# Swin block with a 3x3 depthwise convolution: narrow variances, roots spread by small matmuls, float32r centring, softmax division behind the value product, new orders

**Profiler page.** The page is one execution under the profiler, slowest core; times in us unless marked ns, Lnnn a source line. Parts: engine busy times, 40 slices in busy tenths (PEclk is TensorE's granted clock), DMA queues, the critical chain, the costliest instruction groups (busy, mean ns, idle before and its releaser), DMA issues.

```text
span 507.1 us, 15863 instructions; the slowest of 8 cores (505.3 to 507.1 us)
## 1 busy us (share of the span) xinstructions
PE 480.4 (95%) x6888; PEld 356.6 (70%) x6888; DVE 463.1 (91%) x715; ACT 457.0 (90%) x750; POOL 312.3 (62%) x208
## 2 busy tenths in 40 slices
PE   7767899999999999999999999999999999999886
PEld 6555677777777777777777777777777777777653
DVE  7899999999999999999999999999999999986621
ACT  3335999999999999999999999999999999999974
POOL 4136677767766676667766676667666676665530
PEclk9695999999999999999999999999999999999999
DMA  4300010111110010111110110111110110000000
GB/s 102 107 24 23 2 44 23 39 40 40 39 40 24 32 44 22 40 40 38 40 38 22 36 44 22 38 40 40 39 40 19 38 43 2 19 19 17 17 17 33
DMA packets 10500, 17.54 MB, mean 35 GB/s; under 512 B 1803, under 2 KB 6078, under 8 KB 10430
## 3 DMA queue, kind: packets, MB, share of 16 engines
q1 hardware_dynamic: 10430, 16.52, 11.0%
HBM read 10.01 MB, written 6.43 MB: 32 GB/s over the span
## 4 chain that ended last, share of the span: by engine, by line
PE 58%; DVE 18%; ACT 14%; POOL 4%; issue 4%; DMA 0%; POOLq 0%; DVEq 0%; ACTq 0%
PE ps_all L927 5%; DVE acc L662 5%; ACT L540 5%; PE ps_all L975 5%; PE ps_all L981 4%; PE ps_all L893 4%; ACT prob_t L491 3%; PE ps_all L906 3%; PE ps_all L902 3%; PE ps_all L1029 3%; PE ps_all L985 3%; PE ps_all L989 3%; PE ps_all L1040 3%; ACT prob_t L485 3%; PE ps_all L1033 3%
## 5 line engine op out<-in xcount | busy, mean ns | idle before, releaser
L662 DVE SCALAR_TENSOR_TENSOR acc<-x_in,columns_sb,acc 128x392 f32<-128x392 f32 (+1 forms) x192 | 134.7, 702 | 1.5
L362 POOL TENSOR_TENSOR prob<-soft,inv_den 128x784 f32<-128x784 f32 x32 | 56.7, 1771 | 75.6 <-DVE inv_den L748 75.6
L346 POOL TENSOR_TENSOR y_r<-y,y_r 128x392 fp32r<-128x392 f32 x32 | 33.4, 1045 | 74.7 <-ACT y_r L448 74.7
L893 PEld LDWEIGHTS ps_all<-late_sb,prob 113*128 113x128 f32 x512 | 53.5, 144 | 19.8 <-issue 6.6
L893 PE MATMUL ps_all<-late_sb,prob 113*128 113x113 f32 x512 | 63.4, 268 | 3.1 <-POOL prob L367 1.8
L367 POOL TENSOR_TENSOR prob<-soft,inv_den 128x784 f32<-128x784 f32 x32 | 55.4, 1730 | 13.8 <-DVE inv_den L758 13.8
L350 POOL TENSOR_TENSOR soft<-soft,neg_max 128x784 f32<-128x784 f32 x32 | 57.9, 1809 | 4.3 <-DVE neg_max L732 4.1
L727 DVE TENSOR_TENSOR soft<-ps_all,table 128x1568 f32<-128x1568 f32 x32 | 57.3, 1790 | 1.9 <-PE ps_all L883 1.8
L355 POOL TENSOR_TENSOR soft<-soft,neg_max 128x784 f32<-128x784 f32 x32 | 57.8, 1807 | 0.0
L372 POOL TENSOR_TENSOR z_r<-z,z_r 128x392 fp32r<-128x392 f32 x32 | 42.3, 1322 | 10.6 <-ACT z_r L513 10.6
L543 ACT ACT_TABLE_LOAD x32 | 41.1, 1283 | 0.6
(11 more groups left out here) (147 smaller groups left out, 1329.6 us busy)
## 6 DMA issues: line engine op xcount, KB each, us to landing
x_in<-in_x SPq DMA_DIRECT2D x28, 261.0 KB, 2.8
out_y<-y_out SPq DMA_DIRECT2D x32, 196.0 KB, 1.9
x_in<-in_x SPq DMA_DIRECT2D x4, 319.0 KB, 2.9
late_sb<-in_late SPq DMA_DIRECT2D x1, 640.0 KB, 5.8
qkv_centre_sb<-in_qkv_centre SPq DMA_DIRECT2D x1, 256.0 KB, 4.7
wmask<-in_win_mask SPq DMA_DIRECT2D x1, 196.0 KB, 5.9
bias_q<-rel_rows SPq DMA_DIRECT2D x7, 10.7 KB
bias_q<-bias_q SPq DMA_DIRECT2D x1, 75.0 KB
```

The costliest lines, as they stand in the source:

```text
L362: pool.tensor_tensor(prob[:, n % 2, 0 * ROWS_H:1 * ROWS_H, 0:N], half_of_soft(n, 0), per_row(inv_den, 0), ALU.mult).then_inc(prob_ready[0], 1)
L662: return dve.scalar_tensor_tensor(out=sums, in0=src(dy, dx), scalar=scale, in1=sums, op0=ALU.mult, op1=ALU.add)
L893: ins = pe.transpose(to[:, p * 128:p * 128 + QUERIES], prob[0:QUERIES, n % 2, m:m + 2, :].rearrange("q e k -> q (e k)"), ident[0:QUERIES, ...
```

**Timings so far.**

- time, median of 3 runs: 508.75 us (508.57 to 508.76)
- profiled execution: 508.88 us, span of its slowest core 507.1 us
- busy, share of the span: PE 95%, DVE 91%, ACT 90%, POOL 62%, PEld 70%
- chain that ended last: PE 58%, DVE 18%, ACT 14%, POOL 4%, issue 4%

**Computes.**

```python
x = depthwise_conv3x3(x, kernel with centre 0) + x        # 32 x 56 x 56 x 128, float32
y = layernorm(x) * w + b; y = roll(y, (-3, -3))
q, k, v = split(windows_7x7(y) @ qkv_w.T)                 # 64 windows of 49 tokens, 8 heads of 16
a = softmax(q @ k.T * scale + relative_bias + shift_mask)
x = x + roll(unwindow(a @ v @ proj_w.T + proj_b), (3, 3))
z = layernorm(x) * w + b
return x + gelu(z @ fc1_w.T + fc1_b) @ fc2_w.T + fc2_b    # hidden width 512
```

**Patch.**

- Centring: the centring matrix is also folded into the q, k, v and fc1 weights in advance, so the layer norm multiplies x itself (not the centred x) by the root. The centred x is only squared. It is made from two float32r products of a rounded x (new on ScalarE) and its remainder (new on GpSimd).
- Variance: four matmuls of 98 columns put the four quarters of a strip on 32 partitions each; logarithm and root work on 98 columns; eight small matmuls spread the root over the partitions again in four banks.
- Softmax: the exponentials go straight to `prob`, and GpSimd no longer divides. VectorE inverts and transposes the sums, they go through a buffer in memory (`rows_d`) and come back spread over partitions, and VectorE multiplies the value product by them (before, ScalarE copied it).
- More buffers, another use of the PSUM banks, and a new order on every engine with operations of ten different ages; the large weights load before the second strip.

```diff
+            def put_d(n):
+                sp.wait_ge(inv_turned, n + 1)
+                sp.dma_start(bass.AP(tensor=rows_d.tensor, offset=n % ROWS_D * 32 * C, ap=[[32, 4], [C, 32], [1, 32]]), inv_across[:, n % INVS, :]).then_inc(inv_stored[n % ROWS_D], 16)
+            def get_d(n):
+                landed(sp, inv_stored, n)
+                sp.dma_start(inv_wide[:, n % INVS], bass.AP(tensor=rows_d.tensor, offset=n % ROWS_D * 32 * C,
+                                                            ap=[[PAIRS * C, HEADS], [0, HD], [1, PAIRS * C]])).then_inc(inv_in[n % INVS], 16)
...
# GpSimd
+            def lowx_1(n):
+                pool.wait_ge(x0_hi, n + 1)
+                pool.tensor_tensor(x0_r[:, n % XRS, 1, :], strip_x0(n), x0_r[:, n % XRS, 0, :].bitcast(F32), ALU.subtract).then_inc(x0_lo, 1)
...
-            def probabilities_0(n):
...
-                pool.tensor_tensor(prob[:, n % 2, 0 * ROWS_H:1 * ROWS_H, 0:N], half_of_soft(n, 0),
-                                   per_row(inv_den, 0), ALU.mult).then_inc(prob_ready[0], 1)
...
+                on(shift_0, t - 18)
+                on(shift_1, t - 18)
+                on(low_1, t - 16)
+                on(low_2, t - 21)
+                on(lowx_1, t - 14)
+                on(lowx_2, t - 19)
...
# ScalarE
+            def highx_1(n):
+                act.wait_ge(conv_done, n + 1)
+                act.activation(x0_r[:, n % XRS, 0, :], strip_x0(n), ACT.Copy).then_inc(x0_hi, 1)
...
-                act.activation(lnv1[:], ps("variance_1"), ACT.Ln, bias=eps[:]).then_inc(lnv1_ready, 1)
+                act.activation(lnv1[:, n % SQS, :], bank("variance_1", n)[:, 0:CHUNK], ACT.Ln, bias=eps[:]).then_inc(lnv1_ready, 1)
...
-                act.activation(half_of_soft(n, 0), half_of_soft(n, 0), ACT.Exp).then_inc(exp_ready[0], 1)
+                act.activation(half_of_prob(n, 0), half_of_soft(n, 0), ACT.Exp).then_inc(exp_ready[0], 1)
...
# VectorE
-                dve.tensor_tensor(by_window(y[:]), windows(ps("centre_1")), windows(rstd1[:]), ALU.mult).then_inc(y_ready, 1)
+                dve.wait_ge(rstd1_mm, n + 1)
+                for e in range(2):
+                    ins = dve.tensor_tensor(every_other(by_window(y[:, n % YS, :]), e), every_other(windows(strip_x0(n)), e),
+                                            four_banks("spread_1", n)[:, :, e * N:(e + 1) * N].rearrange("p w (r j) -> p w r j", r=WS), ALU.mult)
...
+            def inverses(n):
                 dve.wait_ge(den_sum[1], n + 1)
...
+            def inv_t(n):
+                dve.wait_ge(den_ready, n + 1)
+                dve.transpose(inv_across[:, n % INVS, :], inv_den[:, n % INVS, :]).then_inc(inv_turned, 1)
+
+            def attention(n):
+                landed(dve, inv_in, n)
+                dve.wait_ge(pv_mm, n + 1)
+                dve.tensor_tensor(windows(attn[:, n % ATTNS, :]), by_window(ps("prob_by_v", n)),
+                                  inv_wide[:, n % INVS].rearrange("c p (e q) -> c (p e) q", e=2)[:, :, 0:N]
+                                  .rearrange("c w (r j) -> c w r j", r=WS), ALU.mult).then_inc(attn_ready, 1)
...
+                dve.tensor_tensor(z[:, n % ZS, :].rearrange("p (g t) -> p g t", g=4), x1[:, n % X1S, :].rearrange("p (g t) -> p g t", g=4),
+                                  four_banks("spread_2", n)[:, :, 0:CHUNK], ALU.mult).then_inc(z_ready, 1)
...
+                on(tap_6, t - 14)
+                on(sums_1, t - 18)
+                on(tap_7, t - 14)
+                on(inverses, t - 18)
+                on(attention, t - 19)
+                on(add_table, t - 17)
+                on(inv_t, t - 18)
+                on(residual_1, t - 19)
+                on(tap_2, t - 13)
+                on(tap_0, t - 12)
+                on(maxima_0, t - 17)
+                on(tap_3, t - 13)
+                on(residual_2, t - 22)
+                on(normalise_1, t - 15)
+                on(maxima_1, t - 17)
+                on(tap_4, t - 13)
+                on(normalise_2, t - 20)
+                on(copy_v_odd, t - 16)
+                on(sums_0, t - 17)
+                on(tap_5, t - 13)
+                on(tap_1, t - 12)
...
# TensorE
+                pe.matmul(ps("centre_1", n), centre_r[:], x0_r[:, n % XRS, 0, :], start=True, stop=False)
+                pe.wait_ge(x0_lo, n + 1)
+                pe.matmul(ps("centre_1", n), centre_r[:], x0_r[:, n % XRS, 1, :], start=False, stop=True).then_inc(xc1_mm, 1)
...
-                pe.matmul(ps("variance_1"), mean_w[:], sq1[:], start=True, stop=True).then_inc(var1_mm, 1)
...
+                for j in range(4):
+                    ins = pe.matmul(bank("variance_1", n)[32 * j:32 * j + 32, 0:CHUNK], mean_w[:, 0:32],
+                                    pair_of_windows(sq1[:, n % SQS, :], j), start=True, stop=True, tile_position=(0, 32 * j))
+                ins.then_inc(var1_mm, 1)
+
+            def spread_1(n):
...
+                pe.wait_ge(root1_ready, n + 1)
+                after(pe, biased, n - 1)
+                after(pe, pt_ready[1], n - 2)
+                for e in range(2):
+                    for j in range(4):
+                        ins = pe.matmul(four_banks("spread_1", n)[64 * e:64 * e + 64, j, 0:CHUNK],
+                                        ident[32 * j:32 * j + 32, 32 * j:32 * j + 1].broadcast_to([32, 64]),
+                                        root1[32 * j:32 * j + 32, n % SQS, :], start=True, stop=True)
+                ins.then_inc(rstd1_mm, 1)
```

More of the change, by code:

```diff
@@ L36 @@
 HALO_ROWS = SIDE + 4
-IN, X0S, VS, SOFTS, X1S, GELUS = 3, 4, 4, 2, 2, 1
-TAPS = [(dy, dx) for dy in range(3) for dx in range(3) if (dy, dx) != (1, 1)]
-BANK = {"centre_1": 4, "variance_1": 1, "product_q": 2, "product_k": 0, "product_v": 5, "transposes_0": 6,
-        "transposes_1": 4, "prob_by_v": 0, "projection": 6, "centre_2": 3, "variance_2": 7, "fc1_0": 6,
-        "fc1_1": 4, "fc1_2": 7, "fc1_3": 7, "fc2": 5}
+IN = 5
+X0S = 7
+VS = 4
+SOFTS = 2
+X1S = 4
+GELUS = 2
+ACCS = 3
+SQS = 2
+RSTDS = 2
+YS = 2
+QS = 2
+PROBS = 2
+INVS = 2
+ATTNS = 2
+ZS = 2
+OUTS = 2
+ROWS_D = 2
+PTS = 1
+XRS = 2
+LATE = 7
+TAPS = [(dy, dx) for dy in range(3) for dx in range(3) if (dy, dx) != (1, 1)]
+BANK = {"spread_1": (0,), "spread_2": (0,), "centre_1": (4,), "variance_1": (5,),
+        "product_v": (6,), "product_q": (2,), "product_k": (5,), "scores": (1,),
+        "transposes_0": (5,), "transposes_1": (1,), "prob_by_v": (0,), "projection": (0,),
+        "centre_2": (3,), "variance_2": (6,), "fc1_0": (6,), "fc1_1": (5,),
+        "fc1_2": (4,), "fc1_3": (3,), "fc2": (7,)}
 COLUMNS = (("taps", 9), ("proj_b", 1), ("norm1_w", 1), ("norm1_b", 1), ("norm2_w", 1), ("norm2_b", 1),
@@ L52, with build @@
 N_PAIRS = N_SCALARS + CPB_HID + REL * REL
-def build(nc, x, columns, pairs, qkv_centre, win_mask, late, rel_rows, out):
+def build(nc, x, columns, pairs, qkv_centre, win_mask, late, rel_rows, rows_d, out):
     with ExitStack() as ctx:
@@ new lines, in build @@
+        sq2 = sb("sq2", [C, SQS, TOK])
+        lnv2 = sb("lnv2", [C, SQS, CHUNK])
+        root2 = sb("root2", [C, SQS, CHUNK])
+        z = sb("z", [C, ZS, TOK])
+        z_r = sb("z_r", [C, ZS, 2, TOK], F32R)
+        gelu = sb("gelu", [C, GELUS, HB, TOK])
+        y_out = sb("y_out", [C, OUTS, TOK])
+        early = soft[:, 0].rearrange("p g t -> p (g t)")
+        feat = early[0:2, 0:6 * REL * REL].rearrange("p (n k) -> p n k", n=6)
+        hidden = soft[:, 1].rearrange("p g t -> p (g t)")[:, 0:2 * REL * REL].rearrange("p (n k) -> p n k", n=2)
@@ L148, in build, with ps, two_banks, four_banks @@
+        def ps(name, n):
+            return bank(name, n)[:, 0:TOK]
+        def two_banks(name, n):
+            b = BANK[name][n % len(BANK[name])]
+            return ps_all[:, b:b + 2, :]
+        def four_banks(name, n):
+            b = BANK[name][n % len(BANK[name])]
+            return ps_all[:, b:b + GROUPS, :]
         pairs_in = sem("pairs_in")
@@ L173, in build @@
         wqk_lo = sem("wqk_lo")
+        wqk_ready = sem("wqk_ready")
+        wfc1_ready = sem("wfc1_ready")
+        folded = sem("folded")
+        centre_ready = sem("centre_ready")
         v_weights = sem("v_weights")
@@ L177, in build @@
         x_loaded = [sem(f"x_loaded{n}") for n in range(IN)]
-        y_stored = [sem(f"y_stored{n}") for n in range(2)]
-        tap_done = [sem(f"tap_done{n}") for n in range(len(TAPS) - 1)]
+        y_stored = [sem(f"y_stored{n}") for n in range(OUTS)]
+        inv_stored = [sem(f"inv_stored{n}") for n in range(ROWS_D)]
+        inv_in = [sem(f"inv_in{n}") for n in range(INVS)]
+        tap_done = [sem(f"tap_done{n}") for n in range(7)]
         conv_done = sem("conv_done")
-        y_ready = sem("y_ready")
@@ L184, in build @@
[L184 to L208, removed]
+        x0_hi = sem("x0_hi")
@@ L211, in build @@
+        x0_lo = sem("x0_lo")
+        xc1_mm = sem("xc1_mm")
+        sq1_ready = sem("sq1_ready")
+        var1_mm = sem("var1_mm")
+        lnv1_ready = sem("lnv1_ready")
```

(198 more changed lines are left out.)

441 lines of the change are left out of this document (167 added, 274 removed).

**Predicted.** The prediction took VectorE to bound the kernel at about 14.2 us a strip: 508.75 us, less roughly 2 us over 32 strips, plus 6 us for the deeper pipeline, gave about 512 us, with a range of 492 to 530 us.

**After the run.** Change in run time: +7.9%.

The change makes the kernel slower: 548.98 us (median of 4 runs, 548.79 to 549.14) against 508.75 us, a ratio of 1.0791 with a 95% interval of 1.0773 to 1.081. The profiled execution took 548.79 us, and the span of its slowest core is 547.0 us. In some executions the cores of one die show a lower granted clock and take longer; all times here are medians of the other, fast ones (two of the five executions in “Both together”, at 548.91 and 549.72 us, are left out).

A forecast was written before the change was run, and what follows sets the result against it.

The forecast's parts named there:

- the tap of 1.18 us: VectorE, kernel before: a tap takes 0.5 to 0.6 us, but 1.18 us while GpSimd works beside it.
- VectorE as the engine that sets the strip: Steady strips: VectorE gets fuller and sets about 14.2 us a strip; TensorE about 1.0 and ScalarE about 0.6 us less.
- VectorE's waits, 0.5 us a strip to be won back: VectorE, steady strips: waits of roughly 0.5 us a strip that the other engines' slack can remove.
- Added work, 0.48 us: VectorE, each strip: attention product about 0.48, second normalise and transpose about 0.15, merged reciprocals 0.16 back: 0.48 us more.
- The merged reciprocals: VectorE, each strip: merging them gives 0.16 us back.
- Contention unchanged: VectorE's taps beside GpSimd: reordered taps run before GpSimd starts, two new GpSimd operations run beside others; contention taken as unchanged.
- the new subtractions for x that the forecast feared: GpSimd gains two subtractions of 1.0 to 1.4 us, which run beside other taps.
- The ends, 6 us: Pipeline ends: ten steps from first tap to output instead of six; 6 us more counted.
- its bound of 11 us: Pipeline ends: three more steps without taps at 13.4 us, three tap-only at about 4.5: at most 11 us more.
- The other side, a strip of 13.6 us near 494 us: Reordered taps mostly miss GpSimd's work; a strip takes 13.6 us, the kernel ends near 494 us; chance of faster 0.41.

The follow-up runs named there:

- Both together: The changed kernel with GpSimd's two low subtractions cut to 8 columns and no division, transpose or transfers, the copy on ScalarE: 500.35 us, ratio 0.9843.

**Why the prediction was wrong.**

The measured cause: VectorE sets the length of a strip, and the change made a strip 0.9 us longer (14.25 to 15.15 us; 14.31 to 15.31 in the mean), while everything it saved was saved on engines that were then no longer the fullest. VectorE got 0.66 us more work of its own, and its eight convolution taps, slowed by GpSimd before and after, together took 0.26 us more. What they lose to GpSimd is now in one place: the last tap waits for about 1.5 us. It reads two operands from SBUF, and the new orders put it exactly beside two GpSimd subtractions that do the same. With only this tap moved three places back in VectorE's order and a rounding two places back in ScalarE's, and nothing left out, the kernel took 523.9 us instead of 549.0. With the two subtractions cut to 8 of 392 columns it took 504.7 us. The kernel before (508.75 us) makes them in full and loses time to them too, and was not run with them cut, so these two numbers don't compare like with like.

The kernel before shows the same wait, and the forecast misread it. It took the tap of 1.18 us as one slowed by GpSimd's subtraction of the maxima, which starts at 250.47 us. But GpSimd's operation ahead of that one, the low half of y (L346), was already running when this tap began:

```profile
249.48 1.03 POOL L346 TENSOR_TENSOR y_r<-y,y_r 128x392 fp32r<-128x392 f32 x1 [2.07 <-ACT y_r L448]
251.73 0.98 DVE L662 SCALAR_TENSOR_TENSOR acc<-x_in,columns_sb,acc 128x392 f32<-128x392 f32 x1
```

The tap of 1.18 us lasted from 249.75 to 250.93 us, 0.42 us beyond the end of the low half (250.51). It is the next tap, the second line, that waits for the subtraction of the maxima: it ends at 252.71 us, again 0.42 us beyond (252.29). So the low subtraction that stops the last tap after the change already stopped a tap before it. The steps of the forecast one by one:

- **VectorE as the engine that sets the strip: right.** After the change it is busy for 94.26 of 95 us, TensorE for 84.19, ScalarE for 83.03. TensorE's busy time in a strip fell by about 0.7 us and ScalarE's by about 0.7 (estimates from the busy times of these stretches and the length of a strip), where 1.0 and 0.6 were forecast; both were worth nothing.
- **VectorE's waits, 0.5 us a strip to be won back: wrong.** This is the step that turned the forecast for the steady strips round. In the kernel before, one more VectorE operation of 0.47 us in each strip cost 0.33 us a strip (518.4 us in all), so only about 0.14 us was free. The profile before had shown it: VectorE was busy for 93.93 of 95 us, so its waits for other engines were 0.16 us a strip at most.
- **Added work, 0.48 us: too small, 0.66 us.** Counted from start to start, all that VectorE does apart from taps went from 8.56 to 9.22 us. The attention product takes 0.48 and the transpose 0.12 us, as thought; normalising from the spread roots and its small waits for TensorE added about 0.3, and shorter waits elsewhere took some back. The merged reciprocals, from which 0.16 us was hoped, gave nothing: the one takes 0.37 us from its start to the next, the two took 0.16 each. With transpose and product gone (ScalarE copying instead), the kernel took 527.7 us, 21.3 less, of which part was a shorter wait of the tap.
- **Contention unchanged: near in size, wrong in kind.** The eight taps of a strip took 5.69 us before and 5.95 after. Before, the excess was spread over several taps. After the change, the taps behind the maxima do escape, as forecast, and the seven other taps run at 0.53 to 0.54 us from start to start. But the last one takes 2.2 instead of 0.75 us, and not because of the new subtractions for x that the forecast feared; it is the old ones, for y and z, in a new place.
- **TensorE's clock: not in the forecast.** In the steady part of the kernel after, VectorE waits three times for TensorE between two images, 2.25, 1.62 and 1.59 us, right after the granted clock was low (0.79 in the 8 us around the second wait), and these are 5.5 of the 26.9 us of the steady strips. In the kernel before the clock is 1.00 there. With the tap moved, or the subtractions short, the waits all but vanish (at most 0.56 us) and the clock is 1.00 from 120 to 440 us; why it falls in the one kernel and not in the others, and how much of the waits it makes, no run isolates.
- **The ends, 6 us: too small, 15.2 us** (13.0 with the three steps without taps, which give 2.2 back). The second table addition starts at 53.52 instead of 45.67 us, and 40.3 instead of 33.0 us pass from the last one to the end. The deeper pipeline was seen, but even its bound of 11 us was too low: VectorE builds the bias table at 35.7 instead of 25.8 us. No run isolates how much of this is depth and how much the longer preparation of weights; in the run with short subtractions the same points lie at 52.6 us and 40.2 us before the end, so it has little to do with the wait of the tap.
- **The other side, a strip of 13.6 us near 494 us: half true.** That is the strip that taps free of the two subtractions give (13.63 us measured, 13.71 in the mean), but it ends at 504.7 us, since the two ends cost 15 us. Past that ScalarE holds the strip: with VectorE's division gone as well the kernel took 500.4 us, with ScalarE's operations on the chain one behind the other.

Summed over the span: 26.9 us in 27 steady steps, 15.2 us at the two ends, 2.2 us given back in the three steps without taps, which makes the 39.9 us.

On the contention, the Trainium skill, page "SBUF — State Buffer", section "Who interferes with whom", says that a VectorE instruction with two SBUF inputs contends with a GpSimd instruction that reads SBUF, and that the shared pair of ports is an exclusive lock. This case's traces agree: 21 columns took 0.98 us and ended with the 1.32 us subtraction beside them. The same section says that a VectorE instruction with at most one SBUF input, outside its two-port modes, does not contend; here too the trace agrees: with the tap moved away the subtractions took 1.03 and 1.02 us beside a reduction, a reciprocal and products from PSUM, and the attention product and the table addition beside them 0.57 and 1.78 us.

**What to carry to other kernels.**

When three engines are each about 99% busy, count the change on each of them from start to start, take no more room than its idle time in the stretch until a run has shown it (one more small operation in each step of the kernel before is a cheap one), and expect savings elsewhere to be worth nothing as soon as one engine gets more. Lay out a new order with an eye on which VectorE and GpSimd operations run at the same time: GpSimd's subtractions belong beside VectorE's reductions and products from PSUM, not beside its taps. A deeper pipeline costs at both ends; together with a longer preparation of the weights it was 15 us here.

**What was not expected of the hardware.**

- The wait doesn't scale with the size of the instruction that waits. A piece of 21 columns took 0.98 us, because it came while a GpSimd subtraction ran; the tap, made in two pieces, waited twice. Between two GpSimd operations back to back the first piece got through (the second of them took 1.32 instead of about 1.02 us), and the second piece waited again.
- In these traces it mattered which started first. Where the tap started 0.15 us ahead of GpSimd, its two pieces took 1.51 us together and GpSimd's operation 1.33; where GpSimd started 0.06 us ahead, they took 2.27 and 1.02 us. The edit that shifted the two engines by 0.2 us against each other was made elsewhere (the division left out), and was worth 0.76 us a strip at this tap.
- TensorE's granted clock fell in the steady part of the kernel after, for about 3.4 us between two images (an estimate), after 9 us in which TensorE was busy for 7.80; right behind it VectorE, the fullest engine, waited 1.62 us for TensorE. Of two kernels with TensorE busy for 88 to 89 of 95 us it fell in one (the division left out) and not in the other (the tap moved). No run shows why.
